# First unit's bases by TensorE transposes instead of through DRAM, with other orders around the first units

**Trace summary.** One profiled execution on the slowest core, in us unless ns is written; L12 is line 12 of the kernel. 1 busy time (PEld: TensorE's weight loads), 2 busy tenths in 40 slices (PEclk: granted clock), 3 DMA queues, 4 the chain that ended last, 5 costly groups with the idle time before them and its releaser, 6 DMA issues.

```text
span 1549.0 us, 14875 instructions
## 1 busy us (share of the span) xinstructions
PE 1463.2 (94%) x4432; PEld 780.9 (50%) x4432; DVE 1356.7 (88%) x1259; ACT 826.2 (53%) x847; POOL 995.2 (64%) x628
## 2 busy tenths in 40 slices
PE   0389999999999999999999999999999999999989
PEld 0144455555555555555555555555555555555533
DVE  0177899999999999999999999999999999999910
ACT  0156555556656555555665555555665655554522
POOL 6788888888888858878587858878587840000000
PEclk9989999999999999999999999999999999999999
DMA  3498878888988988888788888888889887786400
GB/s 87 110 229 208 227 181 208 211 206 203 211 217 205 213 210 200 214 210 209 203 218 212 213 207 204 210 204 211 207 205 220 205 218 204 193 216 153 129 0 1
DMA packets 124576, 294.04 MB, mean 190 GB/s; under 512 B 38016, under 2 KB 48144, under 8 KB 124368
## 3 DMA queue, kind: packets, MB, share of 16 engines
q1 hardware_dynamic: 98000, 264.62, 68.7%
q10 hardware_dynamic: 6528, 23.33, 4.6%
q0 software_dynamic: 19968, 5.15, 3.0%
HBM read 269.61 MB, written 23.34 MB: 189 GB/s over the span
## 4 chain that ended last, share of the span: by engine, by line
PE 83%; POOL 9%; issue 3%; DVE 3%; DMA 1%; ACT 0%; DVEq 0%; ACTq 0%
PE psB L348 38%; PE psA L348 12%; POOL emb L328 9%; PE psB L366 6%; PE psB L373 6%; PE psB L369 6%; PE psA L356 2%; PE psB L356 2%; PE psB L441 2%; PE psA L373 2%; PE psA L369 2%; PE psA L366 2%; PE psA L340 2%; PE psA L421 1%; PE psA L423 1%
## 5 line engine op out<-in xcount | busy, mean ns | idle before, releaser
L328 POOL DMA_INDIRECT emb<-in_tbl,ids_all x624 | 995.0, 1594 | 265.9 <-issue 187.1
L348 PE MATMUL psB<-z,w 128*128 128x512 f32 x1536 | 690.5, 596 | 3.6 <-DVE z L588 3.6
L515 ACT ACTIVATE z_hi<-z_split 128x1024 fp32r<-128x1024 f32 x288 | 304.6, 1058 | 487.6 <-DVE z_split L588 443.0
L348 PEld LDWEIGHTS psB<-z,w 128*128 128x128 f32 x1536 | 289.2, 190 | 367.6 <-issue 329.1
L588 DVE TENSOR_TENSOR z<-h_quad,x_lay 128x1024 f32<-128x1024 f32 x352 | 417.3, 1215 | 16.5 <-PE psB L348 8.7
L596 DVE TENSOR_TENSOR z_lo<-z_split,z_hi 128x1024 fp32r<-128x1024 f32 x288 | 351.4, 1220 | 6.1 <-ACT z_hi L515 6.1
L588 DVE TENSOR_TENSOR z_split<-h_quad,x_lay 128x1024 f32<-128x1024 f32 x224 | 270.7, 1220 | 0.6 <-ACT h_quad L495 0.6
L495 ACT ACTIVATE h_quad<-psA 32x1024 f32<-32x1024 f32 x256 | 259.3, 1013 | 3.9
L348 PE MATMUL psA<-z,w 128*128 128x512 f32 x512 | 244.1, 600 | 10.7 <-DVE z L588 10.7
L366 PE MATMUL psB<-z_hi,w_hi 128*128 128x512 f32 x448 | 158.9, 436 | 0.0
L348 PEld LDWEIGHTS psA<-z,w 128*128 128x128 f32 x512 | 97.6, 191 | 110.3 <-issue 104.3
(11 more groups left out here) (49 smaller groups left out, 766.4 us busy)
## 6 DMA issues: line engine op xcount, KB each, us to landing
x_lay<-x_rows SPq DMA_DIRECT2D x1152, 128.0 KB, 5.7
x_more<-x_rows SPq DMA_DIRECT2D x64, 512.0 KB, 7.4
bases<-x_rows SPq DMA_DIRECT2D x64, 468.0 KB
x_rows<-x_ring ACTq DMA_DIRECT2D x32, 512.0 KB
x_lay<-x_rows SPq DMA_DIRECT2D x64, 256.0 KB, 4.0
emb<-in_tbl,ids_all POOLq DMA_INDIRECT x624
x_last<-x_rows SPq DMA_DIRECT2D x64, 128.0 KB, 6.9
x_rows<-x_ring ACTq DMA_DIRECT2D x32, 200.0 KB
```

The costliest lines, as they stand in the source:

```text
L328: nc.gpsimd.indirect_dma_start(emb[t % 2][:, f * D:(f + 1) * D], None, tables[f], bass.IndirectOffsetOnAxis(ids_all[:, t, f:f + 1], 0)).th ...
L348: mm = nc.tensor.matmul(ps[:, cs], w, z[WHOLE_NO[place] % NZ][0:k, cs], start=first, stop=last)
L515: nc.scalar.activation(z_hi[n % NS][0:k, :], z_split[n % NS][0:k, :], ACT.Copy).then_inc(z_hi_made, 1)
```

**Old kernel.**

- time, median of 3 runs: 1551.75 us (1549.23 to 1553.01)
- the profiled execution: 1550.9 us, span 1549.0 us
- TensorE (PE) busy: 1463.2 us, 94%
- VectorE (DVE) busy: 1356.7 us, 88%
- ScalarE (ACT) busy: 826.2 us, 53%
- GpSimd (POOL) busy: 995.2 us, 64%
- chain that ended last: PE 83%, POOL 9%, issue 3%, DVE 3%, DMA 1%

**Reference program.**

```python
e = jnp.stack([tbl_0[ids[:, 0]], ..., tbl_38[ids[:, 38]]], axis=1)      # [2048, 39, 16]
z0 = jnp.einsum('bid,bjd->bdij', e, e).reshape(B, D, F0 * F0)           # 39 * 39
cur0 = jax.nn.relu(jnp.einsum('bdk,kl->bld', z0, W0))                   # 128 outputs
next_h, direct0 = jnp.split(cur0, 2, axis=1)                            # 64 and 64
z1 = jnp.einsum('bid,bjd->bdij', e, next_h).reshape(B, D, F0 * Fk)      # 39 * 64
cur1 = jax.nn.relu(jnp.einsum('bdk,kl->bld', z1, W1))
z = jnp.sum(jnp.concatenate([direct0, cur1], axis=1), axis=-1)
h = jnp.concatenate([z, dense_ctx], axis=1)
h = jnp.maximum(h @ W_top1 + b_top1, 0.0)
h = jnp.maximum(h @ W_top2 + b_top2, 0.0)
y = h @ W_top3
```

**Change tried.** The bases of unit 0 are spread by VectorE (`spread_base`, into two stretches of x_lay), transposed by TensorE into psB and copied from there, one by VectorE and one by ScalarE; the DRAM loads of bases for unit 0 are gone. The relus of a first layer are cut in three functions; for unit 0 VectorE copies the first quad from h_pair. The first layer of unit 2 is interleaved after later steps of unit 1 (`LATE_AFTER`), unit 2 is turned before step 18 of unit 0 in place of step 13, and ScalarE's spread and keep of unit 2 stand between the relus of unit 1.

```diff
--- before.py
+++ after.py
@@ -37,6 +37,7 @@
 WHOLE1 = tuple(s for s in range(STEPS1) if s not in SPLIT1)
 ORDER0 = SPLIT0 + WHOLE0
 AFTER = (0, 2, 4, 6, 8, 10, 12)
+LATE_AFTER = (6, 8, 10, 12, 14, 16, 17)
 NZ = 4
 NS = 3
 NX = 6
@@ -55,7 +56,12 @@
 
 def turn_before(u):
 
-    return 13 if u == 0 else 3
+    return 18 if u == 0 else 3
+
+
+def after(u):
+
+    return LATE_AFTER if u == 1 else AFTER
 
 
 def lay_parts(n):
@@ -65,12 +71,12 @@
 
 def at0(u, s):
 
-    return s if u == 0 else STEPS0 + STEPS * (u - 1) + AFTER[s] + 1 + s
+    return s if u == 0 else STEPS0 + STEPS * (u - 1) + after(u - 1)[s] + 1 + s
 
 
 def at1(u, s):
 
-    return STEPS0 + STEPS * u + s + (sum(a < s for a in AFTER) if u < UNITS - 1 else 0)
+    return STEPS0 + STEPS * u + s + (sum(a < s for a in after(u)) if u < UNITS - 1 else 0)
 
 
 WHOLE_AT = sorted([at0(u, s) for u in range(UNITS) for s in WHOLE0] + [at1(u, s) for u in range(UNITS) for s in WHOLE1])
@@ -127,6 +133,10 @@
         base = [bases[:, c * C:(c + 1) * C] for c in range(2)]
         more = [x_ring[:, :], x_more[:, 0:C], x_more[:, C:2 * C]]
 
+        def base_spread(c):
+            n = c * DH * SH * (P // SH + 1)
+            return x_lay[:, n:n + DH * SH * (P // SH + 1)].rearrange("p (d r) -> p d r", d=DH)
+
         def lay(u, m):
             n = (LAYS * u + m) % NX
             return x_lay[:, n * C:(n + 1) * C]
@@ -165,6 +175,9 @@
         wrapped = sem("wrapped")
         spread = sem("spread")
         x_turned = sem("x_turned")
+        base_spread_made = sem("base_spread_made")
+        base_turned = sem("base_turned")
+        base_made = [sem(f"base{n}_made") for n in range(2)]
         x_kept = sem("x_kept")
         x_stored = sem("x_stored")
         base_loaded = [sem(f"base{n}_loaded") for n in range(2)]
@@ -286,11 +299,10 @@
             sp.dma_start(feat_d[H:P, B // 2:B], dense_t[1]).then_inc(dense_loaded, 16)
 
             sp.wait_ge(x_stored, 32)
-            load_base(0, 0)
-            load_base(0, 1)
             load_more(0, 1)
             load_more(0, 2)
             load_halves(0)
+            sp.wait_ge(base_turned, 2)
             load_lay(0, 0)
             load_last(0)
             load_lay(0, 1)
@@ -324,6 +336,8 @@
             for t in range(TILES):
                 if t >= 2:
                     pool.wait_ge(spread, 2 * t - 2)
+                if t == 2:
+                    pool.wait_ge(base_spread_made, 2)
                 for f in range(F):
                     nc.gpsimd.indirect_dma_start(emb[t % 2][:, f * D:(f + 1) * D], None, tables[f],
                                                  bass.IndirectOffsetOnAxis(ids_all[:, t, f:f + 1], 0)).then_inc(gathered[t % 2], 16)
@@ -397,6 +411,11 @@
 
             pe.wait_ge(ident_loaded, 16)
             turn_x(0)
+            for c in range(2):
+                pe.wait_ge(base_spread_made, c + 1)
+                for d in range(DH):
+                    last = nc.tensor.transpose(half(psB, c)[:, d * P:(d + 1) * P], base_spread(c)[:, d, 0:P], ident[:, :])
+                last.then_inc(base_turned, 1)
             turn_x(1)
             pe.wait_ge(w0_made, 1)
             pe.wait_ge(w0_lo_made, 1)
@@ -409,8 +428,8 @@
                     if s == turn_before(u) and u + 2 < UNITS:
                         turn_x(u + 2)
                     step1(u, s)
-                    if s in AFTER and u + 1 < UNITS:
-                        step0(u + 1, AFTER.index(s))
+                    if s in after(u) and u + 1 < UNITS:
+                        step0(u + 1, after(u).index(s))
 
 
             def top1(c):
@@ -477,7 +496,7 @@
                 act.dma_start(x_rows[u, 0:P, :], x_ring[:, :]).then_inc(x_stored, 16)
                 act.dma_start(x_rows[u, P:RING, :], x_ring[P - ROWS0:RING - ROWS0, :]).then_inc(x_stored, 16)
 
-            def relu0(u):
+            def relu0_first(u):
                 act.wait_ge(z_used, at0(u, STEPS0 - 1) + 1)
                 h = half(psA, u)
                 if u >= 1:
@@ -488,17 +507,20 @@
                 for n in range(2):
                     op = nc.scalar.activation(h_half[n * H:(n + 1) * H, :], h[0:H, n * BANK:(n + 1) * BANK], ACT.Relu)
                 op.then_inc(h_half_made, 1)
-                if u >= 2:
+
+            def relu0_quad(u, k):
+                if u >= 2 and k == 0:
                     act.wait_ge(z_made, at1(u - 2, STEPS1 - 1) + 1)
-                for k in range(2):
-                    for n in range(4):
-                        op = nc.scalar.activation(h_quad[u % 2][k][n * QUAD:(n + 1) * QUAD, :],
-                                                  h[k * QUAD:(k + 1) * QUAD, :], ACT.Relu)
-                    op.then_inc(h_quad_made[k], 1)
+                for n in range(4):
+                    op = nc.scalar.activation(h_quad[u % 2][k][n * QUAD:(n + 1) * QUAD, :],
+                                              half(psA, u)[k * QUAD:(k + 1) * QUAD, :], ACT.Relu)
+                op.then_inc(h_quad_made[k], 1)
+
+            def relu0_direct(u):
                 if u >= 4:
                     act.wait_ge(sum0_done, u // 4 * 2)
                 rows = slice(0, H) if u % 4 >= 2 else slice(H, P)
-                nc.scalar.activation(half(r0, u)[rows, :], h[H:P, :], ACT.Relu).then_inc(relu0_done, 1)
+                nc.scalar.activation(half(r0, u)[rows, :], half(psA, u)[H:P, :], ACT.Relu).then_inc(relu0_done, 1)
 
             def relu1(u):
                 act.wait_ge(z_used, at1(u, STEPS1 - 1) + 1)
@@ -516,20 +538,28 @@
 
             def body(u):
                 for s in range(STEPS1):
-                    if s == turn_before(u) - 2 and u + 2 < UNITS:
+                    if s == turn_before(u) - 2 and 0 < u < UNITS - 2:
                         if u % 2 == 0:
                             wrap(u // 2 + 1)
                         spread_x(u + 2)
-                    if s == turn_before(u) + 2 and u + 2 < UNITS:
+                    if s == turn_before(u) + 2 and 0 < u < UNITS - 2:
                         keep_x(u + 2)
                     if s in SPLIT1:
                         high(at1(u, s), P)
-                    if s in AFTER and AFTER.index(s) in SPLIT0 and u + 1 < UNITS:
-                        high(at0(u + 1, AFTER.index(s)), P)
+                    if s in after(u) and after(u).index(s) in SPLIT0 and u + 1 < UNITS:
+                        high(at0(u + 1, after(u).index(s)), P)
                     if s == 7 and u >= 1:
                         relu1(u - 1)
                 if u + 1 < UNITS:
-                    relu0(u + 1)
+                    relu0_first(u + 1)
+                    if u == 0:
+                        wrap(1)
+                        spread_x(2)
+                    relu0_quad(u + 1, 0)
+                    if u == 0:
+                        keep_x(2)
+                    relu0_quad(u + 1, 1)
+                    relu0_direct(u + 1)
 
             act.wait_ge(w0_made, 1)
             nc.scalar.activation(w0_hi[:, :, :], w0[:, 0:len(SPLIT0), :], ACT.Copy).then_inc(w0_hi_made, 1)
@@ -539,10 +569,14 @@
             spread_x(0)
             keep_x(0)
             spread_x(1)
+            act.wait_ge(base_turned, 2)
+            nc.scalar.activation(base[1], half(psB, 1), ACT.Copy).then_inc(base_made[1], 1)
             high(at0(0, SPLIT0[0]), P)
             keep_x(1)
             high(at0(0, SPLIT0[1]), P)
-            relu0(0)
+            relu0_first(0)
+            relu0_quad(0, 1)
+            relu0_direct(0)
             for u in range(UNITS):
                 body(u)
             act.wait_ge(w1_lo_made, 1)
@@ -606,7 +640,10 @@
                 if s == 0:
                     dve.wait_ge(x_kept, u + 1)
                 if t == 0:
-                    dve.wait_ge(base_loaded[c], 32 * u + 32)
+                    if u == 0:
+                        dve.wait_ge(base_made[c], 1)
+                    else:
+                        dve.wait_ge(base_loaded[c], 32 * u)
                 elif c == 0:
                     dve.wait_ge(more_loaded[t - 1], 16 * u + 16)
                 make(at0(u, s), C, base[c], more[t])
@@ -654,13 +691,21 @@
                 sum_over_d(r1, t + (t + 1) // 2)
                 add_last(r1, slice(0, P), feat_c, t, sum1_done)
 
+            def first_quad():
+                for n in range(4):
+                    op = nc.vector.tensor_copy(h_quad[0][0][n * QUAD:(n + 1) * QUAD, :],
+                                               h_pair[n % 2 * H:n % 2 * H + QUAD, :])
+                op.then_inc(h_quad_made[0], 1)
+
             def body(u):
                 for s in range(STEPS1):
+                    if u == 0 and s == 2:
+                        first_quad()
                     step1(u, s)
                     low_before(at1(u, s))
-                    if s in AFTER and u + 1 < UNITS:
-                        step0(u + 1, AFTER.index(s))
-                        low_before(at0(u + 1, AFTER.index(s)))
+                    if s in after(u) and u + 1 < UNITS:
```

(20 more changed lines are left out.)

**Outcome.** Run time stayed within half a per cent, up by 0.18%.

With the change the kernel takes 1553.92 us (median of 31 runs, 1552.66 to 1556.54) against 1550.79 us for the kernel before (31 runs beside them): a ratio of 1.0018, 95% interval 1.0013 to 1.0024. By the ratio that is about 2.8 us slower (3.1 us between the medians), and inside the 0.3% that the forecast called the same. The profiled execution has a span of 1551.9 us.

The account below looks back on a forecast made before the run. It took TensorE to bound the kernel from about 194 us on, and the table gathers before 192.90. The bases' gain counted zero and VectorE's copies cost 2.1 us: 1551.75 + 2.1, about 1554 us, range 1548 to 1560.

Parts of the forecast that it names:

- the 0.3% that the forecast called the same: Whole kernel: a time within 0.3% of the kernel before, given chance 0.62; faster 0.10, slower 0.28.
- the gathers are the longer strand at the start, and a gain at the first product dies at the third tile: Start to 192.90 us: third tile's last gather, landing 7.37 us after 184.15, makes the bases' gain worth nothing.
- first product at 62 to 63 us, behind three sets of eight transposes and a copy, and 4 to 5 us left: First product, before at 68.00: sets of 1.94 us from 55.43, copy about 1.2 us; 5 to 6 us sooner.
- the relus that start late, with the spread behind them, are a second strand near 193 us, level with the gathers: ScalarE, third unit: relus start two steps before use; 8.20 us of quads, then the spread, end near 193 us.
- the sum: Whole kernel: 1551.75 us plus 2.1 us for delayed gathers, about 1554 us.
- each us of VectorE work costs 0.2 gathers, seven copies of 8.6 us cost 2.1 us: GpSimd's gathers at the start: some seven added VectorE copies, at most 1.23 us each, cost 1.7 gathers, about 2.1 us.
- the strongest way to the other side: Third tile: last gather lands in 2 us instead of 7.37, the gain comes through, about 1546 us.
- the forecast rise of 2.1 us: Gathers' path: VectorE's added copies delay GpSimd by 1.7 gathers, adding about 2.1 us to the kernel.

**Why the prediction was right, and which of its terms were off.**

The kernel got 2.8 us slower because TensorE goes on 3.06 us later at one place, at 197.05 in place of 193.99 us: at the first split product behind the wrap and spread of the third tile, which ScalarE has to do first. From this product on both kernels need 1355 us. Two late strands meet on ScalarE there. The one that ended last is the gathers': the tile's last gather landed at 194.58 in place of 191.52 us. The other is made by the new orders: the third unit's relus ended at 192.94 in place of 186.14, and with ten gathers left out of the second and the third tile, so that nothing waited for a gather, the changed kernel was still slower than the kernel before with all of its gathers (1553.83 us, ratio 1.0013, 1.0004 to 1.0022). The 4.85 us that the bases made on the chip had gained at the second unit did not get as far as the gather. The new orders had spent them: at the third unit's first second-layer product VectorE waited 3.69 us for the late relus and was 2.47 us behind the kernel before, and TensorE came to its wait only 0.37 us sooner than before.

- **Said: the gathers are the longer strand at the start, and a gain at the first product dies at the third tile.** Right for the transposed bases by themselves. Alone, with the old orders, they took 1553.45 us (ratio 1.0007, 0.9996 to 1.0018), with ScalarE waiting 8.22 us for the second and 7.96 us for the third tile. When ten gathers were left out of both tiles, the same kernel took 1543.93 us (ratio 0.9958), and the kernel before with the same gathers left out 1547.90 us (ratio 0.9973). The gain was there and was hidden. In the kernel with all of the change it was already gone ahead of the third tile, which the prediction did not say.
- **Said: first product at 62 to 63 us, behind three sets of eight transposes and a copy, and 4 to 5 us left.** It came at 60.55, since its copy needs only the first base and so stands behind two sets: it began at 59.21, while TensorE was at the second base's transposes until 60.59. 4.85 us were left at the second unit, of which about 1 us was work put off. The term holds.
- **Said: the relus that start late, with the spread behind them, are a second strand near 193 us, level with the gathers.** The relus ended at 192.94, 1.66 us before ScalarE could wrap, but wrap and spread come on top. This strand alone would have let TensorE go at about 195.4 (192.94 and the 2.45 us from wrap to release), not at 194: it was taken 1.4 us too short, which is an estimate from the trace. With the gathers shortened the changed kernel let TensorE go at 195.63. The new orders without the transposed bases took 1559.66 us (ratio 1.0052, 1.0038 to 1.0066), 6.8 us late at this point. The new orders therefore eat the front gain and more by themselves, gathers or not; the prediction gave them no term in the sum.
- **Said: each us of VectorE work costs 0.2 gathers, seven copies of 8.6 us cost 2.1 us.** There are ten copies, and they took 5.9 us (0.65, 0.21, 0.71, 0.21, 1.23 and 2.90, the third and the last figure for two and four of them); at the prediction's price that is 1.5 us. The 117th gather was issued 1.88 us late, of which 0.19 us stood already at the 39th (51.69 in place of 51.50), before any of the new work. The issues beside the copies were lengthened by 0.55 us in all (1.26, 1.02 and 1.09 us in place of 0.94). Up to the 117th issue VectorE was busy 5.7 us more than in the kernel before, 102.2 in place of 96.6 us, which is the copies: the multiplies were as many, but stood elsewhere in time. With them early the gathers were 6.84 us late at the 79th, and most of that was made up again. How much each part gives to the 1.88 us was not isolated. As a price for any work of VectorE the figure does not hold: of nearly equal work at the start, 9.8 us of multiplies with a wait after each let 8 gathers out in 10.0 us, as an idle VectorE does, 9.7 us of copies 7 in 10.2 us, and 9.2 us of unbroken multiplies 5 in 9.4 us. Those kernels had ratios of 0.9997, 1.0012 and 1.0020.
- **Left out of the sum:** the landing of that gather, 8.55 us in place of 7.37, which is 1.18 of the 3.06 us. In the other traces in which this gather was waited for it was between 6.3 and 8.7 us, so part of it may be chance. That the gather would land in 2 us and let the gain through, named as the strongest way to the other side, did not occur in any of them.

That the forecast of 1554 us stands beside a measured 1553.92 is partly luck. The direction and the place are right and rest on the gathers, but the forecast rise of 2.1 us met one of 2.8 us that is made up otherwise: 1.88 us of late issue and 1.18 us of longer landing in the trace, with a second strand, left out of the sum, 1.66 us behind them.

The Trainium skill, page SBUF — State Buffer, section Who interferes with whom, states that VectorE and GpSimd share one pair of a read and a write port, that a VectorE copy in a two-port mode locks it for the whole instruction, and that a VectorE instruction with two SBUF inputs is in the way of a GpSimd instruction that reads SBUF. What was measured has the same direction: copies within SBUF lengthened the issues (1.15 us in place of 0.94), and a copy from PSUM at 59.21 us left the gather beside it at 0.94; in which mode the copies ran, no run here shows. The same section infers from a probe that a two-input product does not hold up the issue of such a DMA; here the measurement decides otherwise, 1.97 us in place of 0.94 in unbroken runs.

What stays open: how the 1.88 us divide between the copies and the multiplies that moved, and why the shift at the 117th gather exceeds the local cost of the extra work (0.9, 1.7 and 4.1 us against 1.9, 3.6 and 6.5) in all three runs with work added. Each of these shifts is a difference of two single traces.

**What to carry to other kernels.**

When the chain of waits runs through another engine up to some point, price a gain ahead of that point at zero until that engine's own work is earlier; shorten the other strand in an experiment to see what the gain would be worth. Check the second strand too: moving work later so that one wait fits can make the engine that follows it late by more than was gained. And count work put on VectorE against GpSimd's gathers, by what kind of work it is and whether it runs without gaps.

**What the runs showed of the hardware that was not expected.**

Issuing an indirect gather took 0.94 us beside an idle VectorE and 1.97 us beside an unbroken run of 128x1024 multiplies from SBUF, one issue for two multiplies (2.27 us). The same eight multiplies with a semaphore wait after each, which cost VectorE 0.25 us in 10.04, left the issues at 0.95 to 0.96 us from the second one on. So it is not the share of busy time that holds GpSimd up, about 98% in both. The missing gap is the likely cause; the unbroken multiplies also wrote to eight different tiles, and that was not tried apart.

Where ScalarE waited for it, the third tile's last gather landed 6.3 to 8.7 us after the start of its issue, the second tile's in the kernel with transposed bases alone 3.65 us after (issued at 116.56, waited for until 120.21).
